# Histogram halves nine to every four gather chunks, and the first record chunk's position chains ahead of its block load

## The chip, the cores and the metric

One core of a Trainium2 chip runs the whole kernel in one launch. The metric is the device time of that launch in microseconds (us). Times with two decimals below are places on the clock of one profiled execution, counted from its first instruction.

## What is computed

The reference is a stack of four graph layers with a layer norm ahead of each, on 12,500 nodes of 64 features and 212,500 edges sorted by destination. Only the first layer's edge work and what is derived from the edge lists matter here:

```
edge_features = x[src] * (1 + coef * edge_weight)          # layer 0, both directions of each edge
pooled = relu(edge_features @ pool_w.T + pool_b)
agg    = segment_max(pooled, dst)                          # runs of equal dst
cnt    = segment_sum(1, node)                              # edges of each node, by dst and by src
seg_sum, seg_max = segment_sum / segment_max(edge data, src)   # layer 3 and others need the edges in order of src
```

The edges come sorted by dst. For everything that is summed or maximised by src the kernel sorts them by src itself: it counts the edges of every node (a histogram), turns the counts into start rows, and then writes each edge's record into its place.

## The kernel before

The edges are padded to 1664 tiles of 128 (`TILES`), which makes 208 chunks (`NCH`) of two halves of four tiles (`KC`); the loops run over 52 rounds (`NIT`) of four chunks. Nodes are 98 blocks of 128 (`NJ`). Each engine runs its own instruction list in order; semaphores tie them together. Three stretches follow one another and concern the change.

**Pass 1, the gathers.** GpSimd (POOL) issues eight indirect gathers a chunk, `G<-node_table` (L821), into one of four slots of `G`, and needs the chunk's indices (SP's `IDX` load, L592) and the slot's release (`g_used`). VectorE (DVE) scales the chunk (`pre1`, L2067 and L2069), then builds the one-hot rows of two half chunks (`onehots`, L2045: 16 instructions a half), with the running maximum of the chunk before between them (`scan1`, L2052). TensorE (PE) turns the chunk (`fwd`, L956), adds each half's one-hots into three histograms that stand open in two PSUM banks (`hist`, L1065: 8 matmuls a half), and turns the scanned chunk back (`back`, L965). ScalarE (ACT) does the Relu and the copy out (L1565, L1492), and at every second chunk issues two writes of zeros, one into `fill_rows` and one into `adj` (`zeroes`, L1557 and L1552). SP also writes the chunk out (L553).

**Between the passes.** After the last chunk PE closes the histograms (L1083). DVE copies and sums them (L2097 to L2102), PE adds the row offsets (L1088), DVE makes start rows (L2105 to L2111), PE turns them to one node a row (L1093), and DVE works out each node's rows (L2114 to L2137; the signal `rows_ready` is L2138). POOL waits for that signal and then issues 98 indirect writes `fill_rows<-T` (L836), one for each node block. When all have landed (`filled`) SP reads one node number (L620, issued earlier), copies that node's table row into `fill_rows` (L624), waits for it (L625), and starts pass 2.

**Pass 2, the records.** SP loads a chunk's block of `fill_rows` (L633), every second chunk its masks (L547), and its attributes (L642). `fwd2` on PE (L1157) turns the block, DVE scans it (`scan2`, L2052), PE turns it back (`back2`, L1165), and ACT makes messages of it (L1613), of which the last four of a chunk are made in the first half of the next chunk's chain. Beside that runs the position chain, two halves a chunk (`chain`, L1138 to L1151, with `turn` L1117 and `pairs` L1127): PE looks up where each edge goes, ACT copies counters and turned one-hots (L1608, L1602), DVE makes one-hots (L2155), compares (`same`, L2163), reads the look-up (`look`, L2172) and stores the positions (`pos`, L2182). ACT also fills four columns of the record (`payload`, L1594 to L1596). POOL waits for attributes, payload, messages and positions of a chunk and then issues eight indirect writes `records<-RT,IDX` (L851). PE's list begins with `fwd2(0, 0)`, so the first position chain stands behind the first block load. After the fourth chunk ACT issues one strided write of `dinv` to memory (L1650).

What comes behind (the cells of an adjacency matrix, L895, and the layers that read it) starts when the last record has landed.

Of the kernel before, what the change touches and what calls it, by code (L numbers as in the profile page):

```python
# [32 lines left out]
ALU = mybir.AluOpType  # L33
# [34 lines left out]
def gnn_kernel(nc, n_nodes, n_edges, a, out):  # L68
# [40 lines left out]
    with ctx:  # L109
# [337 lines left out]

        def dbc(ap, n):
            return bass.AP(tensor=ap.tensor, offset=ap.offset, ap=[[0, n], [1, ap.shape[-1]]])
# [10 lines left out]
        def dve_at(what):  # L460
            return sem("dve_at"), DVE_AT.index(what) + 1

        def pe_at(what):
            return sem("pe_at"), PE_AT.index(what) + 1

# [27 lines left out]
        def _(sp):  # L493
# [308 lines left out]
        def _(pool):  # L802
# [30 lines left out]
            pool.wait_ge(sem("fill_zero"), 16 * NCH // 2)  # L833
            pool.wait_ge(*dve_at("rows_ready"))
# [114 lines left out]
        def _(pe):  # L949
# [119 lines left out]
            def step1(it, i, first):  # L1069
                c = it * 4 + i  # L1070
                fwd(i, Gs[:, i % 2, :], c, sem("gs_ready"), c + 1)
                hist(c * 2, 0)
                if not (first and i == 0):
                    back((i - 1) % 4, c - 1, c - 1)
                hist(c * 2 + 1, 1)
            for i in range(4):
                step1(0, i, True)
            for it in range(1, NIT):
                for i in range(4):
                    step1(it, i, False)  # L1080
            back(3, NCH - 1, NCH - 1)
            for b, h in ((0, 0), (0, 1), (1, 0)):
                pe.matmul(hist_of(b, h), ident[:, 0:NJ], HC[:, 0, :], start=False, stop=True,  # L1083
                          skip_group_check=True).then_inc(sem("hist_sum"), 1)


            pe.wait_ge(*dve_at("row_sums"))
            pe.matmul(bank(6)[0:NJ, 0:2], below[0:NJ, 0:NJ], hoff[0:NJ, :], start=True, stop=True).then_inc(sem("pe_at"), 1)  # L1088


            pe.wait_ge(sem("starts_ready"), 3)
            for i in range(4):
                t = pe.transpose(bank(7)[:, i * NJ:(i + 1) * NJ], HC[0:NJ, i, :], ident[0:NJ, 0:NJ])  # L1093
            t.then_inc(sem("pe_at"), 1)
# [391 lines left out]
        def _(act):  # L1486
# [80 lines left out]
            def step1(it, i, first):  # L1567
                if i % 2 == 0:
                    zeroes(it * 4 + i)
                relu1(i, it * 4 + i)  # L1570
                if not (first and i == 0):
                    rcopy(it, (i - 1) % 4, it * 4 + i - 1, (it if i else it - 1) * 16 if not first else 0)
            for i in range(4):
                step1(0, i, True)

            zeroes(4)
            relu1(0, 4)
            rcopy(0, 3, 3, 0)
            for i in range(1, 4):
                step1(1, i, False)  # L1580
            for it in range(2, NIT):
                for i in range(4):
                    step1(it, i, False)
            rcopy(NIT - 1, 3, NCH - 1, (NIT - 1) * 16)
            root(2)
# [61 lines left out]
            for i in range(4):  # L1647
                step2(0, i, True, False)
# [271 lines left out]
        def _(dve):  # L1920
# [160 lines left out]
            def step1(it, i, first):  # L2081
                c = it * 4 + i
                pre1(it, i)
                onehots(c * 8, 0, c * 2, 4)
                if not (first and i == 0):
                    scan1(it if i else it - 1, (i - 1) % 4, first and i == 1)
                onehots(c * 8 + 4, 1, c * 2 + 1, 4)
            for i in range(4):
                step1(0, i, True)
            for it in range(1, NIT):  # L2090
                for i in range(4):
                    step1(it, i, False)
            scan1(NIT - 1, 3, False)


            dve.wait_ge(sem("hist_sum"), 3)
            then(dve.tensor_copy(HC[0:NJ, 0, :], bank(5)[0:NJ, 0:P]))  # L2097
            then(dve.tensor_copy(HC[0:NJ, 4, :], bank(4)[0:NJ, 0:P]))
            then(dve.tensor_tensor(HC[0:NJ, 1, :], HC[0:NJ, 4, :], bank(4)[0:NJ, P:2 * P], ALU.add))
            for i in range(2):  # L2100
                then(dve.tensor_tensor_scan(HC[0:NJ, 2 + i, :], ones[0:NJ, :], HC[0:NJ, i, :], 0.0, ALU.mult, ALU.add))
                then(dve.tensor_copy(hoff[0:NJ, i:i + 1], HC[0:NJ, 2 + i, P - 1:P]))  # L2102
            dve.sem_inc(sem("dve_at"), 1)
            dve.wait_ge(*pe_at("row_offs"))
            then(dve.tensor_copy(hoff[0:NJ, :], bank(6)[0:NJ, 0:2]))  # L2105
            for i in range(2):
                then(dve.tensor_tensor(HC[0:NJ, 2 + i, :], HC[0:NJ, 2 + i, :], HC[0:NJ, i, :], ALU.subtract))
                dve.tensor_scalar(HC[0:NJ, 2 + i, :], HC[0:NJ, 2 + i, :], hoff[0:NJ, i:i + 1], None, ALU.add)\
                   .then_inc(sem("starts_ready"), 1)
            dve.wait_ge(sem("starts_ready"), 2)  # L2110
            dve.tensor_tensor(HC[0:NJ, 4, :], HC[0:NJ, 4, :], HC[0:NJ, 3, :], ALU.add).then_inc(sem("starts_ready"), 1)  # L2111
            dve.wait_ge(*pe_at("starts_t"))
            for i in range(2):
                dve.tensor_copy(cnt[i][:, :], bank(7)[:, i * NJ:(i + 1) * NJ])  # L2114
                then(dve.tensor_copy(beg[i][:, :], bank(7)[:, (2 + i) * NJ:(3 + i) * NJ]))
            dve.sem_inc(sem("dve_at"), 1)
# [7 lines left out]
            for i in range(2):  # L2124
# [8 lines left out]
            row_of(None, beg[0][:, :], nb[:, :])  # L2133

            then(dve.tensor_scalar(na[:, :], has[0][:, :], float(-(1 << 22)), float(1 << 22), ALU.mult, ALU.add))
            then(dve.tensor_tensor(nb[:, :], nb[:, :], na[:, :], ALU.add))
            then(dve.tensor_copy(begrow[:, :], nb[:, :]))  # L2137
            dve.sem_inc(sem("dve_at"), 1)  # L2138
            then(dve.tensor_scalar(nb[:, :], cnt[1][:, :], 1.0, None, ALU.max))
            then(dve.reciprocal(rcnt[:, :], nb[:, :]))  # L2140
            then(dve.tensor_scalar(pen2[:, :], span[1][:, :], BIG, -BIG, ALU.mult, ALU.add))
            dve.tensor_scalar(nb[:, :], cnt[0][:, :], 1.0, None, ALU.add).then_inc(sem("root_in"), 1)
            dve.wait_ge(sem("root_out"), 2)
            then(dve.reciprocal(dinv[:, :], na[:, :]))


# [48 lines left out]
            def step2(it, i, first, last):  # L2195
# [4 lines left out]
                if not (first and i == 0):  # L2200
                    look(h - 1, c - 1, (i - 1) % 4, 1)
                    pos(it if i else it - 1, (i - 1) % 4)
# [13 lines left out]
            for i in range(4):  # L2216
                step2(0, i, True, False)
# [604 lines left out]
```

## Time and profile before

| | us |
|---|---|
| median of three runs (lowest, highest) | 10030.97 (10025.64, 10036.65) |
| span of the profiled execution | 10045.0 |
| gathers of pass 1 (L821), first to last start | 95.3 to 2226.3 |
| writes `fill_rows<-T` (L836), first to last start | 2254.3 to 2379.1 |
| record writes of pass 2 (L851), first to last start | 2403.7 to 4538.3 |
| POOL busy | 5365.3 (53%) |

The profiled execution is 14 us longer than the median of the unprofiled runs. Shares of busy time are means over stages with different limits, so the stretch from 2200 to 2480 us has to be read by itself: which engine waits there, and for whom. The columns of each view are told where its first rows stand below.

### The profile page before, as it was taken

Reading aid. Unit: us, or ns where it says so; the run is one execution under the profiler, and the core shown is the slowest. Engines: PE = TensorE matmul, PEld = TensorE weight load, DVE = VectorE, ACT = ScalarE, POOL = GpSimd, SP = SyncE. Lnnn points to the kernel's source line nnn. Section 1 sums busy time; section 2 is a strip of 40 time slices with the busy share of each in tenths; the row PEclk is TensorE's granted clock in tenths of the full one; section 3 lists DMA queues with packets and bytes.
Section 4 is the critical chain, followed back from the end, with each engine's and each line's share of the span. In section 5 each row is a group of like instructions: output and inputs, shape, how many; then the busy total and the mean of one; then the engine's idle time right before and its main releaser. Section 6 shows DMA issues by size and latency. Waiting matters only on the chain.

```text
span 10045.0 us, 151649 instructions
## 1 busy us (share of the span) xinstructions
PE 7038.4 (70%) x44130; PEld 5753.6 (57%) x44130; DVE 7051.9 (70%) x18516; ACT 4855.4 (48%) x7947; POOL 5365.3 (53%) x5426
## 2 busy tenths in 40 slices
PE   3444444443888878870666667994899999998998
PEld 2333333332666667660445555662589898896777
DVE  6777777773666666662558777773688787787777
ACT  1111111112555555550542336883688787785777
POOL 4777777766777777775777777777000000000220
PEclk6555555556777776775776888997999999998999
DMA  4555555543333333339995896763788888886999
GB/s 146 172 168 169 166 174 168 168 153 55 93 93 93 93 92 94 93 88 44 267 265 121 193 215 174 204 195 87 193 277 278 250 280 255 272 281 177 208 212 201
DMA packets 2774801, 1739.57 MB, mean 173 GB/s; under 512 B 1804711, under 2 KB 2613389, under 8 KB 2773941
## 3 DMA queue, kind: packets, MB, share of 16 engines
q1 hardware_dynamic: 2434740, 1298.35, 51.5%
q10 hardware_dynamic: 165920, 277.72, 7.7%
q0 software_dynamic: 173408, 154.46, 6.8%
q8 instruction: 370, 6.06, 0.3%
q14 instruction: 363, 2.97, 0.1%
HBM read 1065.70 MB, written 506.69 MB: 157 GB/s over the span
## 4 chain that ended last, share of the span: by engine, by line
POOL 41%; issue 21%; PE 18%; DMA 9%; DVE 5%; ACT 4%; SPq 1%; POOLq 0%; ACTq 0%; DVEq 0%
POOL adj L895 16%; POOL records L851 12%; PE PS L1289 12%; POOL G L821 12%; DMA raw_f<-adj 3%; DMA pair_raw<-adj 3%; PE PS L1479 2%; ACT ring_f L1777 1%; DMA G<-node_table,IDX 1%; DMA IDX<-in_src_q 1%; ACT ring_f L1900 1%; DVE OH L2045 1%; POOL AG L869 1%; DMA records<-RT,IDX 1%; PE PS L1143 1%
## 5 line engine op out<-in xcount | busy, mean ns | idle before, releaser
L895 POOL DMA_INDIRECT adj<-OH,EA x1664 | 1646.8, 990 | 590.2 <-issue 590.2
L821 POOL DMA_INDIRECT G<-node_table,IDX x1664 | 1625.2, 977 | 600.8 <-issue 590.1
L851 POOL DMA_INDIRECT records<-RT,IDX x1664 | 1614.6, 970 | 544.5 <-issue 497.4
L1289 PE MATMUL PS<-ring_f,terms_r 128*128 128x448 f32 x8232 | 1706.3, 368 | 15.5 <-DVE ring_f L2540 8.9
L2540 DVE CAST ring_f<-raw_f 128x1792 fp32r<-128x1792 uint8 x1323 | 1409.0, 1092 | 378.7 <-DMA raw_f<-adj 247.6
L1777 ACT CAST ring_f<-raw_f 128x1792 fp32r<-128x1792 uint8 x882 | 1467.6, 1691 | 379.7 <-DMA raw_f<-adj 262.8
L1289 PEld LDWEIGHTS PS<-ring_f,terms_r 128*128 128x128 f32 x8232 | 1539.6, 188 | 170.9 <-ACT ring_f L1777 20.4
L1143 PE MATMUL PS<-R 98*128 98x128 f32 x3328 | 989.8, 390 | 0.0
L2052 DVE TENSOR_TENSOR_SCAN S<-M,S,PS 128x512 f32<-128x512 bf16 x621 | 791.3, 1274 | 233.1 <-ACT PS L1666 213.1
L1065 PE MATMUL PS<-OH 128*98 128x128 bf16 x3328 | 453.7, 317 | 632.3 <-DVE OH L2045 632.3
L913 POOL DMA_INDIRECT HC<-node_table,srow x21 | 34.4, 1636 | 1534.9 <-issue 1534.9
L2428 DVE SCALAR_TENSOR_TENSOR AG<-AG,PS 128x1792 bf16<-128x1792 uint8 x294 | 592.3, 2020 | 361.8 <-DMA AG<-adj 220.5
L2045 DVE TENSOR_SCALAR OH<-iota_b,AG 128x128 bf16<-128x128 bf16 (+1 forms) x4480 | 838.5, 287 | 0.0
L1065 PEld LDWEIGHTS PS<-OH 128*98 128x98 bf16 x3328 | 365.8, 199 | 799.0 <-DVE OH L2045 799.0
L2163 DVE TENSOR_TENSOR L<-PS,below 128x512 bf16<-128x512 f32 x416 | 285.5, 686 | 733.4 <-PE PS L1127 721.5
L1565 ACT ACTIVATE PS<-PS,poolb 128x512 f32<-128x512 f32 x208 | 137.7, 662 | 1253.5 <-PE PS L956 1201.0
L932 POOL DMA_INDIRECT ends_b<-runs_e,endrow_src x98 | 147.0, 1500 | 1061.6 <-PE PS L1301 548.9
L1143 PEld LDWEIGHTS PS<-R 98*128 98x128 f32 x3328 | 711.8, 264 | 0.0
L1141 PE MATMUL PS<-OH 128*98 128x128 bf16 x1664 | 473.6, 285 | 315.1 <-ACT R L1608 313.1
L1479 PE MATMUL PS<-ring_f,terms_r 128*128 128x448 f32 x2744 | 609.7, 377 | 74.6 <-DVE ring_f L2754 32.8
L1900 ACT CAST ring_f<-pair_raw 128x1792 fp32r<-128x1792 uint8 x343 | 572.1, 1693 | 176.2 <-PE PS L1479 110.7
L956 PE MATMUL PS<-ident,RT 128*128 128x128 f32 x832 | 232.1, 435 | 596.8 <-DVE RT L2069 595.0
(405 smaller groups left out, 14432.0 us busy)
## 6 DMA issues: line engine op xcount, KB each, us to landing
raw_f<-adj SPq DMA_DIRECT2D x2205, 224.0 KB, 3.7
adj<-Z ACTq DMA_DIRECT2D x105, 1568.0 KB
AG<-adj SPq DMA_DIRECT2D x735, 224.0 KB
G<-records SPq DMA_DIRECT2D x624, 128.0 KB
M<-same_dst SPq DMA_DIRECT2D x416, 128.0 KB
fill_rows<-Z ACTq DMA_DIRECT2D x104, 512.0 KB, 2.9
runs_l<-R SPq DMA_DIRECT2D x208, 256.0 KB
G<-fill_rows SPq DMA_DIRECT2D x208, 256.0 KB
```

Of the source, the lines that this page charges most:

```text
L821: pool.indirect_dma_start(G[:, i, q * D:(q + 1) * D], None, table, bass.IndirectOffsetOnAxis(ap=IDX[:, i, q:q + 1], axis=0)).then_inc(sem( ...
L851: pool.indirect_dma_start(rec, bass.IndirectOffsetOnAxis(ap=IDX[:, i, q:q + 1], axis=0), RT[:, i, q, :], None).then_inc(sem(f"scattered{i} ...
L895: pool.indirect_dma_start(adj_cells, bass.IndirectOffsetOnAxis(ap=CELL[:, at:at + 1], axis=0), VAL[:, at:at + 1], None).then_inc(sem(f"cel ...
L1065: t = pe.matmul(hist_of(b, k % 2 if b == 0 else 0), OH[:, s, 2 * b, k, 0:NJ], OH[:, s, 2 * b + 1, k, :], start=False, stop=False, skip_gro ...
L1143: t = pe.matmul(bank(6 + x)[:, k * P:(k + 1) * P], OHTs[0:NJ, x, k * P:(k + 1) * P], Cs[0:NJ, k, :], start=False, stop=True, skip_group_ch ...
L1289: m = pe.matmul(half_of(x, h)[:, c, :], stat, RINGF[q % NR][:, h * QW + c * HW:h * QW + (c + 1) * HW], start=K == 0, stop=False, skip_grou ...
L1479: m = pe.matmul(half_of(0, h)[:, c, :], stat, RINGF[n % NE][:, h * QW + c * HW:h * QW + (c + 1) * HW], start=p == 0, stop=p == AB - 1, ski ...
L1777: act.copy(RINGF[q % NR][:, :], RAWF[q % NW][:, :]).then_inc(sem("conv_a"), 1)
L1900: act.copy(RINGF[n % NE][:, :], raw[:, 0:2 * QW, K % 2]).then_inc(sem("conv_a"), 1)
L2045: t = dve.tensor_scalar(OH[:, s, d, k, 0:w], iota_b[:, 0:w], key(d, q + k), None, ALU.is_equal)
L2052: return dve.tensor_tensor_scan(S[:, i % 2, :], mask, data, init, op0, op1)
L2540: dve.tensor_copy(RINGF[q % NR][:, :], RAWF[q % NW][:, :]).then_inc(sem("conv_d"), 1)
```

## The change

- The histogram runs ahead of the gathers: chunk c takes the halves `HLO[c]` to `HLO[c + 1]`, nine to every four chunks instead of eight, so that the 416 halves are done at chunk 184 and `CH` is 185. A third half in a chunk stands behind the scan, with the second.
- The steps between the passes become functions that the loop of pass 1 calls: `hist_closed` at chunk `CH`, `starts_by_row` at `CH + 1`, `row_offsets` and `starts_in_all` at `CH + 2`, `starts_turned` and `starts_by_node` at `CH + 3`, `rows_of_nodes` at `CH + 4` and `CH + 5`, `first_rows` at `CH + 6` (with ACT's square root behind it), `degrees` at `CH + 7`. PE's small results go to free columns of banks 4 and 5 instead of banks 6 and 7.
- ACT writes the zeros of `fill_rows` at every chunk of the first half of the pass instead of every second chunk of the whole; those of `adj` stay where they were.
- SP reads the node number and copies its table row three quarters through pass 1; POOL waits for that copy before the 98 writes, and SP no longer does after them.
- The first record chunk's two position chains stand ahead of `fwd2(0, 0)` on PE, ahead of its scan on DVE (one-hots of four halves, `same` of three, `look` of two, `pos`) and ahead of its messages on ACT. Its messages 0 to 3 then stand between its chain and the next chunk's; messages 4 to 7 stay in the first half of chunk 1.

```diff
+        HLO = [min(2 * NCH, c * 9 // 4) for c in range(NCH + 1)]
+        CH = HLO.index(2 * NCH)
...
+                    if it == NIT * 3 // 4:
+                        sp.dma_start(dh[0:1, 0:1], a["dst_ext"][:, H + 1:H + 2]).then_inc(sem("dh_then_v"), 16)
+                        sp.wait_ge(sem("dh_then_v"), 16)
+                        node_h = sp.value_load(dh[0:1, 0:1], min_val=0, max_val=NP - 1)
+                        sp.wait_ge(sem("fill_zero"), 16 * NCH // 2)
+                        sp.dma_start(fill64[1:2, :], table[bass.ds(node_h, 1), :]).then_inc(sem("fill_b"), 16)
...
-            sp.dma_start(dh[0:1, 0:1], a["dst_ext"][:, H + 1:H + 2]).then_inc(sem("dh_then_v"), 16)
-            sp.wait_ge(sem("dh_then_v"), 16)
-            node_h = sp.value_load(dh[0:1, 0:1], min_val=0, max_val=NP - 1)
             sp.wait_ge(sem("filled"), 16 * NJ)
-            sp.dma_start(fill64[1:2, :], table[bass.ds(node_h, 1), :]).then_inc(sem("fill_b"), 16)
-            sp.wait_ge(sem("fill_b"), 16)
+            sp.wait_ge(sem("fwd"), N2)
...
             pool.wait_ge(sem("fill_zero"), 16 * NCH // 2)
+            pool.wait_ge(sem("fill_b"), 16)
             pool.wait_ge(*dve_at("rows_ready"))
...
+            def step1(c):
+                if c == CH + 2:
+                    row_offsets()
+                if c == CH + 3:
+                    starts_turned()
+                fwd(c % 4, Gs[:, c % 2, :], c, sem("gs_ready"), c + 1)
+                for h in range(HLO[c], min(HLO[c] + 1, HLO[c + 1])):
+                    hist(h, h % 2)
+                if c:
+                    back((c - 1) % 4, c - 1, c - 1)
+                for h in range(HLO[c] + 1, HLO[c + 1]):
+                    hist(h, h % 2)
+                if c == CH:
+                    hist_closed()
...
-            fwd2(0, 0)
             turn(0, 0)
             pairs(0, 0)
-            for i in range(4):
+            chain(0, 0, 0, False)
+            chain(0, 0, 1, False)
+            fwd2(0, 0)
+            back2(0, 0)
+            fwd2(0, 1)
+            for i in range(1, 4):
                 step2(0, i, False)
...
             def zeroes(c):
-                act.dma_start(fv[:, bass.ds(c * CE, 2 * CE)], zero_rows[:, 0:2 * CE]).then_inc(sem("fill_zero"), 16)
-                adj_zero(c * (P // 2))
+                if c < NCH // 2:
+                    act.dma_start(fv[:, bass.ds(2 * c * CE, 2 * CE)], zero_rows[:, 0:2 * CE]).then_inc(sem("fill_zero"), 16)
+                if c % 2 == 0:
+                    adj_zero(c * (P // 2))
...
+            act.wait_ge(sem("fwd"), N2)
             payload(0, 0, True)
             oht_copy(0, 0)
-            for i in range(4):
+            half(0, 0, 0, None, None, False)
+            payload(0, 1, True)
+            half(0, 0, 1, None, None, False)
+            act.wait_ge(sem("back2"), 1)
+            messages(0, 0, 0)
+            messages(0, 0, 2)
+            for i in range(1, 4):
                 step2(0, i, True, False)
...
+            def step1(c):
+                pre1(c // 4, c % 4)
+                for h in range(HLO[c], min(HLO[c] + 1, HLO[c + 1])):
+                    onehots(h * KC, h % 2, h, 4)
+                if c:
+                    scan1((c - 1) // 4, (c - 1) % 4, c == 1)
+                for h in range(HLO[c] + 1, HLO[c + 1]):
+                    onehots(h * KC, h % 2, h, 4)
+                if c == CH + 1:
+                    starts_by_row()
+                if c == CH + 2:
+                    starts_in_all()
...
             onehots2(0, 0)
             onehots2(1, 1)
             same(0, 0)
-            for i in range(4):
+            onehots2(2, 2)
+            same(1, 1)
+            look(0, 0, 0, 0)
+            onehots2(3, 3)
+            same(2, 0)
+            look(1, 0, 0, 1)
+            pos(0, 0)
+            scan2(0, 0, True)
+            for i in range(1, 4):
                 step2(0, i, True, False)
```

## Rows read from the trace of the kernel before

**Rows 1.** The page's chain that ended last: shares of the span, by line.
```profile
POOL adj L895 16%; POOL records L851 12%; PE PS L1289 12%; POOL G L821 12%; DMA raw_f<-adj 3%; DMA pair_raw<-adj 3%; PE PS L1479 2%; ACT ring_f L1777 1%; DMA G<-node_table,IDX 1%; DMA IDX<-in_src_q 1%; ACT ring_f L1900 1%; DVE OH L2045 1%; POOL AG L869 1%; DMA records<-RT,IDX 1%; PE PS L1143 1%
```

**Rows 2.** Groups by line, 400 to 2200: xcount | busy us, mean ns | idle before.
```profile
L821 POOL DMA_INDIRECT G<-node_table,IDX x1408 | 1372.2, 975 | 429.2 <-issue 419.1 <-DMA IDX<-in_src_q 9.1 <-DVE RT L2067 0.9
...
L2067 DVE TENSOR_TENSOR RT<-G,EA 128x512 f32<-128x512 f32 x176 | 121.7, 691 | 431.3 <-DMA G<-node_table,IDX 431.3
```

**Rows 3.** Timeline of one chunk in pass 1: start, us, engine, line, count, [idle before].
```profile
2199.70 0.69 DVE L2067 TENSOR_TENSOR RT<-G,EA 128x512 f32<-128x512 f32 x1 [3.09 <-DMA G<-node_table,IDX]
2200.60 1.34 POOL L821 DMA_INDIRECT G<-node_table,IDX  x1 [0.30 <-issue]
...
2204.85 1.36 DVE L2045 TENSOR_SCALAR OH<-iota_b,AG 128x98 bf16<-128x98 bf16 x8
2205.98 0.94 POOL L821 DMA_INDIRECT G<-node_table,IDX  x1 [0.30 <-issue]
2206.75 0.73 DVE L2045 TENSOR_SCALAR OH<-iota_b,AG 128x128 bf16<-128x128 bf16 x4
```

**Rows 4.** Timeline of the hand-over from the gathers to the 98 writes.
```profile
2226.34 0.94 POOL L821 DMA_INDIRECT G<-node_table,IDX  x1 [0.30 <-issue]
...
2254.26 1.02 POOL L836 DMA_INDIRECT fill_rows<-T,begrow  x1 [26.98 <-DVEq L2138]
```

**Rows 5.** Stretch of the start rows' arithmetic: us, DVE busy (x instructions), PE clock, DMA.
```profile
2241.30:2256.10 14.80, 11.40 (x43) 0.61 0.07 20
```

**Rows 6.** Timeline from the last of the 98 writes to the first record write.
```profile
2379.14 0.98 POOL L836 DMA_INDIRECT fill_rows<-T,begrow  x1 [0.31 <-issue]
2381.47 0.63 SPq L624 DMA_DIRECT2D fill_rows<-node_table  x1
2383.41 0.37 SPq L633 DMA_DIRECT2D G<-fill_rows  x1
...
2386.60 1.09 PE L1157 MATMUL PS<-ident,G 128*128 128x128 f32 x4 [139.07 <-issue]
...
2390.05 1.21 DVE L2052 TENSOR_TENSOR_SCAN S<-M,PS 128x512 f32<-128x512 bf16 x1
...
2395.94 0.31 PE L1138 MATMUL PS<-OH,L 128*128 128x128 bf16 x1
...
2398.73 0.74 ACT L1613 ACTIVATE RT<-PS,EA 128x64 f32<-128x64 f32 x2
...
2402.03 0.74 ACT L1613 ACTIVATE RT<-PS,EA 128x64 f32<-128x64 f32 x2
...
2403.68 0.97 POOL L851 DMA_INDIRECT records<-RT,IDX  x1 [23.56 <-ACT RT L1596]
```

**Rows 7.** Stretches: us, busy PE, PEld, DVE, ACT, POOL; PE's clock, DMA share, GB/s.
```profile
2380.00:2400.00 20.00, 11.55 (x71) 9.98 (x71) 7.08 (x29) 5.09 (x21) 0.12 (x1) 0.54 0.53 119
2400.00:2420.00 20.00, 16.06 (x150) 12.86 (x149) 18.39 (x98) 13.34 (x57) 12.63 (x13) 1.00 0.23 66
```

**Rows 8.** Timeline of ACT and POOL, 2420 to 2443: the `dinv` write and who waits.
```profile
2420.48 0.39 ACTq L1650 DMA_DIRECT2D dinv_n<-dinv  x1
...
2442.63 0.22 ACT L1594 ACTIVATE RT<-AG 128x8 f32<-128x8 f32 x1 [16.90 <-DMA records<-RT,IDX]
...
2422.82 0.97 POOL L851 DMA_INDIRECT records<-RT,IDX  x1 [0.30 <-issue]
```

**Rows 9.** Waits of POOL, 2440 to 2475, then 2480 to 4538: total us, times, longest.
```profile
POOL records L851 <- ACT RT L1613: 14.7, 2, 7.8
...
POOL records L851 <- ACT RT L1613: 8.2, 27, 0.3
```

**Rows 10.** Waits of POOL from 4540 to 7000.
```profile
POOL adj L895 <- issue: 582.6, 1639, 83.2
```

**Rows 11.** Stretch in pass 1, columns as in rows 7; and the page's row of ACT's queue.
```profile
400.00:600.00 200.00, 86.62 (x472) 62.89 (x472) 152.52 (x689) 24.36 (x39) 152.76 (x156) 0.50 0.51 163
...
q10 hardware_dynamic: 165920, 277.72, 7.7%
```

More of the change, by code:

```diff
@@ L1094, in _, with hist_closed, row_offsets @@
-            t.then_inc(sem("pe_at"), 1)
+            def hist_closed():
+                for b, h in ((0, 0), (0, 1), (1, 0)):
+                    pe.matmul(hist_of(b, h), ident[:, 0:NJ], HC[:, 0, :], start=False, stop=True,
+                              skip_group_check=True).then_inc(sem("hist_sum"), 1)
+            def row_offsets():
+                pe.wait_ge(*dve_at("row_sums"))
+                pe.matmul(bank(5)[0:NJ, P:P + 2], below[0:NJ, 0:NJ], hoff[0:NJ, :], start=True, stop=True).then_inc(sem("pe_at"), 1)
@@ L1096, in count_of @@
+            for c in range(NCH):
+                step1(c)
+            back(3, NCH - 1, NCH - 1)
             def count_of(h):
@@ L1565, in relu1 @@
                 act.activation(bank(6 + i % 2), bank(i % 2), ACT.Relu, bias=poolb[:, 0:1]).then_inc(sem("pt_free"), 1)
[L1567 to L1583, printed above, removed]
+            def step1(c):
+                zeroes(c)
+                relu1(c % 4, c)
+                if c:
+                    rcopy(c // 4, (c - 1) % 4, c - 1, (c - 1) // 4 * 16)
+                if c == CH + 6:
+                    root(2)
+            for c in range(NCH):
+                step1(c)
             rcopy(NIT - 1, 3, NCH - 1, (NIT - 1) * 16)
-            root(2)
             def payload(it, i, first):
@@ L2079, in scan1 @@
                 scan(i, n, bank(6 + i % 2), ALU.mult, ALU.max, first).then_inc(sem("scanned"), 1)
[L2081 to L2116, printed above, removed]
+            def starts_by_row():
+                dve.wait_ge(sem("hist_sum"), 3)
+                then(dve.tensor_copy(HC[0:NJ, 0, :], bank(5)[0:NJ, 0:P]))
+                then(dve.tensor_copy(HC[0:NJ, 4, :], bank(4)[0:NJ, 0:P]))
+                then(dve.tensor_tensor(HC[0:NJ, 1, :], HC[0:NJ, 4, :], bank(4)[0:NJ, P:2 * P], ALU.add))
+                for i in range(2):
+                    then(dve.tensor_tensor_scan(HC[0:NJ, 2 + i, :], ones[0:NJ, :], HC[0:NJ, i, :], 0.0, ALU.mult, ALU.add))
+                    then(dve.tensor_copy(hoff[0:NJ, i:i + 1], HC[0:NJ, 2 + i, P - 1:P]))
+                dve.sem_inc(sem("dve_at"), 1)
@@ new lines, in starts_in_all @@
+            def starts_in_all():
+                dve.wait_ge(*pe_at("row_offs"))
+                then(dve.tensor_copy(hoff[0:NJ, :], bank(5)[0:NJ, P:P + 2]))
+                for i in range(2):
+                    then(dve.tensor_tensor(HC[0:NJ, 2 + i, :], HC[0:NJ, 2 + i, :], HC[0:NJ, i, :], ALU.subtract))
+                    dve.tensor_scalar(HC[0:NJ, 2 + i, :], HC[0:NJ, 2 + i, :], hoff[0:NJ, i:i + 1], None, ALU.add)\
+                       .then_inc(sem("starts_ready"), 1)
+                dve.wait_ge(sem("starts_ready"), 2)
+                dve.tensor_tensor(HC[0:NJ, 4, :], HC[0:NJ, 4, :], HC[0:NJ, 3, :], ALU.add).then_inc(sem("starts_ready"), 1)
@@ L2118, in row_of, with starts_by_node @@
+            def starts_by_node():
+                dve.wait_ge(*pe_at("starts_t"))
+                for i in range(2):
+                    dve.tensor_copy(cnt[i][:, :], starts_of(i))
+                    then(dve.tensor_copy(beg[i][:, :], starts_of(2 + i)))
+                dve.sem_inc(sem("dve_at"), 1)
             def row_of(dst, e, w):
@@ L2122, in row_of, with rows_of_nodes @@
                 return w
-            for i in range(2):
+            def rows_of_nodes(i):
                 then(dve.tensor_scalar(has[i][:, :], cnt[i][:, :], 1.0, None, ALU.min))
@@ L2141, in _, with first_rows @@
[L2141 to L2144, printed above, removed]
+            def first_rows():
+                row_of(None, beg[0][:, :], nb[:, :])
+                then(dve.tensor_scalar(na[:, :], has[0][:, :], float(-(1 << 22)), float(1 << 22), ALU.mult, ALU.add))
+                then(dve.tensor_tensor(nb[:, :], nb[:, :], na[:, :], ALU.add))
+                then(dve.tensor_copy(begrow[:, :], nb[:, :]))
+                dve.sem_inc(sem("dve_at"), 1)
+                then(dve.tensor_scalar(nb[:, :], cnt[1][:, :], 1.0, None, ALU.max))
+                then(dve.reciprocal(rcnt[:, :], nb[:, :]))
+                then(dve.tensor_scalar(pen2[:, :], span[1][:, :], BIG, -BIG, ALU.mult, ALU.add))
+                dve.tensor_scalar(nb[:, :], cnt[0][:, :], 1.0, None, ALU.add).then_inc(sem("root_in"), 1)
@@ new lines, in degrees, with step1 @@
+            def degrees():
+                dve.wait_ge(sem("root_out"), 2)
+                then(dve.reciprocal(dinv[:, :], na[:, :]))
+            def step1(c):
+                pre1(c // 4, c % 4)
+                for h in range(HLO[c], min(HLO[c] + 1, HLO[c + 1])):
+                    onehots(h * KC, h % 2, h, 4)
+                if c:
+                    scan1((c - 1) // 4, (c - 1) % 4, c == 1)
[5 more added lines that the diff above has]
+                    starts_in_all()
+                if c == CH + 3:
+                    starts_by_node()
+                if c == CH + 4:
+                    rows_of_nodes(0)
+                if c == CH + 5:
+                    rows_of_nodes(1)
+                if c == CH + 6:
+                    first_rows()
+                if c == CH + 7:
+                    degrees()
@@ L2147, in onehots2 @@
+            for c in range(NCH):
+                step1(c)
+            scan1(NIT - 1, 3, False)
             def onehots2(h, s):
@@ L2199, in step2 @@
                 scan2(it, i, first and i == 0)
-                if not (first and i == 0):
+                if not (first and i == 1):
                     look(h - 1, c - 1, (i - 1) % 4, 1)
```

33 lines of the change are left out of this document (7 added, 26 removed).

## The prediction

> **What bounds the kernel now.** I read the page's chain first: POOL's three sets of indirect transfers (L821, L851, L895) hold the largest places in it beside PE's late layers [rows 1]. So the question for each stretch is whether POOL or something else decides, and that is read from POOL's idle time.
>
> In pass 1 POOL decides. Over 1408 gathers it was busy 1372.2 us and idle 429.2, of which 419.1 is "issue", the 0.30 us between any two of its transfers; only 0.9 us is waiting for DVE [rows 2]. DVE on the other hand idled 431.3 us in 176 chunks for the gathered data [rows 2], about 2.45 us a chunk. A chunk takes 8 x (1372.2 + 429.2) / 1408 = 10.24 us.
>
> Then POOL stands still twice. Its last gather starts at 2226.34, its first `fill_rows` write at 2254.26 [rows 4]: 26.98 us in which the last chunk's histogram, the sums and the start rows run one after the other on PE and DVE. Its last `fill_rows` write starts at 2379.14 and the first record write at 2403.68, 23.56 us of idle time [rows 6], in which a node row is copied, a block is loaded and three halves of a position chain run.
>
> In pass 2 POOL decides again: from 2480 on it waits 8.2 us for ACT in 27 pieces of at most 0.3, no more than its usual gap [rows 9]. Only between 2440 and 2475 it stood twice for longer, 14.7 us in all [rows 9]. Behind pass 2 the next long wait of POOL is one of 83.2 us for the cells [rows 10], and the cells are computed from the landed records. So what moves the last record write moves the end by as much.
>
> **Part 1, the histogram and the start rows.** Removed is POOL's wait at 2254.26. With `rows_ready` and the node copy signalled earlier, the first write follows the last gather after the usual 0.30: at 2226.34 + 0.94 + 0.30 = 2227.58 instead of 2254.26, **26.7 us**. What hides the work is the rest of pass 1: `first_rows` stands at chunk 191, 16 chunks or 164 us ahead of the last. The new wait on POOL for the node copy has the 98 writes behind it; the copy is issued after chunk 159, some 490 us earlier.
>
> Moved onto DVE's path are the extra halves. A half is 16 instructions, from 2204.85 to 2206.75 + 0.73 = 2207.48, 2.63 us [rows 3]. A chunk's DVE work runs from 2199.70 to there, 7.78 us, so a chunk of three halves takes 10.4 and the mean is 7.78 + 2.63 / 4 = 8.44, under POOL's 10.24. The one long chunk in four runs over by 0.2 us, against 2 us of slack in its neighbours and three slots of `G` ahead. Cost nothing; with that cover gone, the excess over 10.24 would be paid 185 times.
>
> The start rows' arithmetic now runs beside gathers: 43 instructions, 11.40 us of DVE [rows 5]. What does such work do to POOL? In the one case shown the gather that meets `pre1` took 1.34 instead of 0.94 us, 0.40 for 1.4 us of DVE, while gathers beside the one-hots stay at 0.94 [rows 3]. The mean of 975 ns is this once a chunk. The first `fill_rows` write shows the second case: beside small f32 operations it took 1.02 [rows 4], against 0.98 later [rows 6], so 0.04. Bounds: 0 and 11.4; I take **1.0 us lost**, nearest to the second case for most of the instructions and to the first for the nine with two inputs in SBUF.
>
> The Trainium skill, page "SBUF — State Buffer", section "Who interferes with whom", says more: DVE's copy, cast and `tensor_scalar` can go into a mode in which they hold the port pair they share with GpSimd, and the other one blocks for the whole instruction; a DVE operation with two SBUF inputs contends only with GpSimd's reads. The second half of it agrees with the 1.34 us beside `pre1` [rows 3]; the first half doesn't show in the 0.94 us beside the `tensor_scalar` one-hots. By the rule taken whole, the loss would be the 11.4 us.
>
> SP's node read and copy, moved to chunk 159, hold its queue for some 4 us (L624 to L633 was 1.94 us of it [rows 6]); behind it stands the index load of chunk 160, which has about two chunks of time. The zeros of `fill_rows` come at twice the rate in the first half: by the mean of ACT's queue, 7.7% of 10045 us for 277.72 MB, the extra 26 MB are some 73 us of DMA time within 104 chunks (1065 us), which lifts the share from 0.51 to about 0.58 [rows 11]. Nothing is late by that.
>
> **Part 2, the first block.** The node copy leaves this path: SP issues the block load at 2381.47 instead of 2383.41 [rows 6]. The position chain of chunk 0 (2 halves) runs during the 126 us of the 98 writes. On the path stay, in the clock of before and with its durations [rows 6]: load to `fwd2` 3.19, so 2384.66; `fwd2` 1.09, 2385.75; scan 1.21, 2386.96 (the masks are issued 0.4 us behind the block and have landed); `back2`, the same four transposes as `fwd2`, 1.09, 2388.0; ACT's messages 0 to 3, two pieces of 0.74, 2389.5, and two counter copies, 2390.0. PE's chain for chunk 1 waits there. From such a point in a half (2395.94 + 0.31) to the end of its second message pair (2398.73 + 0.74) before took 3.2 us: 2393.3. POOL started 0.91 us behind the end of the last message (2402.03 + 0.74 to 2403.68): 2394.2. Against 2403.68 that is **9.5 us**. The row names L1596 as releaser, but that payload belongs to a later chunk; the message is the one that was late. I take 9.3, since PE has less to do around its start and its clock, 0.54 in the first stretch (near the 1.2 GHz level) and 1.00 in the next (2.4 GHz) [rows 7], may rise later. Bounds: 1.9, if only the node copy is saved, and 11.5, if the half of chunk 1 were hidden as well (2392.2).
>
> **Part 3, what is late next.** The two stalls at chunks 4 and 5 come from the strided `dinv` write at 2420.48: the last write of chunk 1 was issued at 2422.82 and landed at 2442.63, and the payload of chunk 5 waits for it [rows 8]. Less the usual 0.30 the two stalls are 14.1 us [rows 9]. In the new kernel the `dinv` write keeps its place in ACT's list. Before, it came 16.8 us after the first record write. Now one more half of the chain runs at the low clock, so it comes perhaps 1.5 us later after it, and the last write of chunk 1 (19.1 us after the first) is still caught. Then the stall ends that much later: **1.5 us lost**. Bounds: nothing at 16.8 again or 3 lost; if the write misses chunk 1, about 12 gained.
>
> **Sum** on the profiled execution: 26.7 - 1.0 + 9.3 - 1.5 = 33.5 us, 10045.0 to 10011.5. The median of the runs is 14 us lower; I take the same difference off it: 10031.0 - 33.5 = **9997.5 us**, 0.33% faster.
>
> **Rivals.**
> - *The dinv write falls behind chunk 1's last record write* (it needs 3 us more delay than I give it). Then chunk 5's payload isn't held, chunk 2's is, one chunk further from POOL, and most of 14.1 us goes. Saving 33.5 + 13.5 = 47, 9984. For it: the margin is 2 or 3 us. Against it: ACT's list is the same and three and a half of its five halves run at the same clock.
> - *DVE holds POOL during the start rows* (the page's rule taken whole): 10.4 us more are lost, saving 23.1, 10008. Against it: 0.94 beside the one-hots [rows 3], 1.02 beside f32 work [rows 4].
> - *The chain ahead of the load brings nothing* because chunk 1's chain is what the first record write waits for at the low clock: only the node copy is saved, 26.7 - 1.0 + 1.9 - 1.5 = 26, 10005. Against it: two of three halves are gone.
> - *DVE becomes the bound of pass 1, slower.* The place is the chunk of three halves: if the third half waits for PE's histogram of the first (two slots of one-hots), its 2.63 us turn longer and the mean step goes over 10.24. It decides from there; at 10.5 us a step, 185 x 0.26 = 48 us are lost against 33.5 saved, 10045. Against it: the mean of 8.44 leaves 1.8 us, and PE's 8 matmuls of a half are under way while DVE scans.
> - *No change* would need the start rows to come after the last gather anyway, or POOL's wait to turn up elsewhere in full; 164 us of cover speak against it.
>
> **How the numbers follow.** Forecast 0.64, `dinv` behind chunk 1 0.17, DVE holding POOL 0.06, chain without gain 0.05, slower DVE 0.04, and 0.04 for a gain lost behind pass 2 in the layers. 0.2% (20 us) is about what a measurement of this kernel can tell from no change. Forecast, `dinv` and most of the two smaller savings lie beyond it: faster 0.88; part of the small ones and of the last, same 0.08; slower 0.04. The range takes in the `dinv` rival with 3 us to spare, 9981, and the port rival with 2, 10010.
>
> **What would show it.** Right: POOL's gap between L821 and L836 near 0.3 us; the gap before the first L851 near 14 us; L821 still at 975 ns; two stalls near 7 us at chunks 4 and 5. Wrong: waits of L821 for DVE or the index load, gathers above 1 us in the last 20 chunks, or a stretch from the last record write to the end that is longer than before.

## The result and the profile after

The changed kernel took 10000.21 us in the median of six runs (9986.09 to 10010.72); the kernel before, measured beside it, 10036.12 (six runs, 10025.64 to 10040.48). The ratio is 0.9968, with a 95% interval of 0.9957 to 0.9980: some 36 us faster. Forecast were 9997.5, within 9981 to 10010.

The profiled execution spans 9998.6 us, 46.4 less than before, of which 36.1 lie ahead of the last record write. POOL's marks, by the first and last starts of its lines:

| start, us | before | after | earlier by |
|---|---|---|---|
| last gather | 2226.3 | 2226.2 | 0.1 |
| first `fill_rows` write | 2254.3 | 2227.4 | 26.8 |
| first record write | 2403.7 | 2367.9 | 35.8 |
| last record write | 4538.3 | 4502.2 | 36.1 |
| first write of the cells (L895, now L905) | 4746.8 | 4710.7 | 36.1 |
| last write of the cells | 7030.8 | 6996.6 | 34.2 |
| end of the span | 10045.0 | 9998.6 | 46.4 |

From the last cell write to the end the profiled executions of all the kernels below, whose code is the same there, took 2992 to 3027 us. Some 12 us of the 46.4 come from that stretch, less than it differs by from execution to execution, and nothing ties them to the edit.

Pass 1, the group of the gathers from 400 to 2200 (columns as in [rows 2]); its mean is 972 ns, 975 before:

```profile
L830 POOL DMA_INDIRECT G<-node_table,IDX x1411 | 1371.4, 972 | 430.0 <-issue 422.7 <-DMA IDX<-in_src_q 6.7 <-DVE RT L2088 0.6
```

The timeline of the changed kernel at POOL's two former gaps, answering to [rows 4, 6], and at the `dinv` write, answering to [rows 8]:

```profile
2226.20 0.94 POOL L830 DMA_INDIRECT G<-node_table,IDX  x1 [0.30 <-issue]
2227.45 1.02 POOL L846 DMA_INDIRECT fill_rows<-T,begrow  x1 [0.30 <-issue]
...
2229.71 0.69 DVE L2088 TENSOR_TENSOR RT<-G,EA 128x512 f32<-128x512 f32 x1 [7.71 <-DMA G<-node_table,IDX]
...
2352.55 0.98 POOL L846 DMA_INDIRECT fill_rows<-T,begrow  x1 [0.31 <-issue]
2354.72 0.36 SPq L642 DMA_DIRECT2D G<-fill_rows  x1
...
2357.56 1.11 PE L1174 MATMUL PS<-ident,G 128*128 128x128 f32 x4 [109.19 <-DMA G<-fill_rows]
...
2359.57 1.22 DVE L2073 TENSOR_TENSOR_SCAN S<-M,PS 128x512 f32<-128x512 bf16 x1 [110.04 <-DMA M<-same_dst]
...
2360.85 1.11 PE L1182 MATMUL PS<-ident,S 128*128 128x128 f32 x4 [2.18 <-DVE S L2073]
...
2362.00 1.29 ACT L1627 ACTIVATE RT<-PS,EA 128x64 f32<-128x64 f32 x4 [115.58 <-PE PS L1182]
...
2366.21 0.74 ACT L1627 ACTIVATE RT<-PS,EA 128x64 f32<-128x64 f32 x2
...
2367.87 0.97 POOL L861 DMA_INDIRECT records<-RT,IDX  x1 [14.33 <-ACT RT L1610]
...
2385.45 0.38 ACTq L1671 DMA_DIRECT2D dinv_n<-dinv  x1
...
2409.37 0.22 ACT L1608 ACTIVATE RT<-AG 128x8 f32<-128x8 f32 x1 [18.67 <-DMA records<-RT,IDX]
...
2410.70 0.60 SPq L642 DMA_DIRECT2D G<-fill_rows  x1
...
2418.78 0.96 POOL L861 DMA_INDIRECT records<-RT,IDX  x1 [10.43 <-ACT RT L1627]
...
2422.46 1.12 PE L1174 MATMUL PS<-ident,G 128*128 128x128 f32 x4 [2.98 <-DMA G<-fill_rows]
...
2432.14 0.97 POOL L861 DMA_INDIRECT records<-RT,IDX  x1 [3.44 <-ACT RT L1627]
```

What to see: POOL goes from the last gather to the first `fill_rows` write in its usual 0.30 us. Its second gap is 14.33 us instead of 23.56, and inside it each step waits for the one before: block load, turn, masks, scan, turn back, messages 0 to 3, the first half of chunk 1's chain, messages 4 to 7. The two stalls at chunks 4 and 5 are still there, 10.43 and 3.44 us.

### The profile page after: what moved, and what is told of

The parts are those of the page before. It is cut to its first block, busy times and chain, and to the rows that moved or that the text cites. A ratio compares the mean times of both kernels' runs of the same rounds, so it can differ in the third digit from the quotient of the medians.

```text
span 9998.6 us, 151650 instructions
## 1 busy us (share of the span) xinstructions
PE 7038.7 (70%) x44130; PEld 5768.6 (58%) x44130; DVE 7044.7 (70%) x18516; ACT 4858.1 (49%) x7947; POOL 5366.4 (54%) x5426
## 4 chain that ended last, share of the span: by engine, by line
POOL 43%; PE 23%; issue 20%; DMA 6%; DVE 4%; ACT 2%; SPq 1%; POOLq 0%; DVEq 0%; ACTq 0%
POOL adj L905 16%; PE PS L1310 15%; POOL G L830 13%; POOL records L861 12%; PE PS L1500 3%; DMA pair_raw<-adj 2%; DMA raw_f<-adj 2%; PE PS L1290 1%; POOL fill_rows L846 1%; DMA G<-node_table,IDX 1%; POOL AG L879 1%; ACT ring_f L1921 1%; DVE OH L2066 1%; DMA records<-RT,IDX 1%; DMA IDX<-in_src_q 1%
## 5 line engine op out<-in xcount | busy, mean ns | idle before, releaser
L905 POOL DMA_INDIRECT adj<-OH,EA x1664 | 1648.1, 990 | 590.3 <-issue 590.3
L1627 ACT ACTIVATE RT<-PS,EA 128x64 f32<-128x64 f32 x1664 | 604.9, 430 | 115.6 <-PE PS L1182 115.6
```

Source lines behind the costliest of these rows:

```text
L905: pool.indirect_dma_start(adj_cells, bass.IndirectOffsetOnAxis(ap=CELL[:, at:at + 1], axis=0), VAL[:, at:at + 1], None).then_inc(sem(f"cel ...
```

## The experiments

Kernels that are the same up to a point reach it at places that differ by some microseconds (first to last gather took 2124 to 2137 us in the nine profiled executions), so edits are judged by POOL's gaps, which repeat more closely (14.0 to 14.3 us ahead of the first record write in the five kernels with the change's order there), and by repeated timed runs where a time is claimed. The first four kernels below were timed once each: 10000.24, 10031.72, 10001.21 and 10013.15 us, beside 10044.95 for one run of the kernel before.

### Each half of the change alone

First, the changed kernel with the chains put back behind the block load. PE's part of the edit is shown; ACT's and DVE's lists are put back likewise:

```diff
+            fwd2(0, 0)
             turn(0, 0)
             pairs(0, 0)
-            chain(0, 0, 0, False)
-            chain(0, 0, 1, False)
-            fwd2(0, 0)
-            back2(0, 0)
-            fwd2(0, 1)
-            for i in range(1, 4):
+            for i in range(4):
                 step2(0, i, False)
...
```

> The changed kernel with the first record chunk's chains put back behind its block load on PE, DVE and ACT; the histogram ahead and the early node copy stay. Theory (the two gains add, each at its own gap of POOL): the first fill_rows write stays at 2227.5 us, 26.8 earlier than before; the gap before the first record write grows from 14.3 to about 21.6 us (23.56 less the node copy's 1.94), so the last record write comes at about 4510, 28.7 earlier than before instead of 36.1. Rival (the chain ahead brings nothing because the half chain of chunk 1 at the low clock sets the time anyway): the gap stays at 14 to 15 us and the last record write at 4502.

Its block load, and POOL's writes that had waited:

```profile
2350.26 0.36 SPq L642 DMA_DIRECT2D G<-fill_rows  x1
...
2369.35 0.97 POOL L861 DMA_INDIRECT records<-RT,IDX  x1 [20.27 <-ACT RT L1606]
...
2419.62 0.96 POOL L861 DMA_INDIRECT records<-RT,IDX  x1 [9.73 <-ACT RT L1623]
...
2434.01 0.97 POOL L861 DMA_INDIRECT records<-RT,IDX  x1 [4.48 <-ACT RT L1623]
```

The gap is 20.27 us, 5.9 more than with the chains ahead (7.3 expected). The last record write came at 4503.1, not at 4510, for the most part because this execution's gathers took 4.1 us less than those of the changed kernel (2126.2 against 2130.3 from first to last start); that is the scatter named above and says nothing on the edit.

Second, the kernel before with only the chains moved ahead, again PE's part:

```diff
-            fwd2(0, 0)
             turn(0, 0)
             pairs(0, 0)
+            chain(0, 0, 0, False)
+            chain(0, 0, 1, False)
+            fwd2(0, 0)
+            back2(0, 0)
+            fwd2(0, 1)
...
```

> The kernel before with nothing but the first record chunk's chains moved ahead of its block load; histogram, zeros and node copy as before. Theory: POOL's wait of 26.98 us ahead of the first fill_rows write stays; the gap before the first record write falls from 23.56 to about 16.3 us (14.3 and the node copy's 1.94), so the last record write comes about 7.1 us earlier than before, at 4531. Rival: the gap stays above 21 us because the message half of chunk 1 is what is waited for.

POOL's waits from 2200 to 2480 in this kernel (total us, times, longest):

```profile
POOL fill_rows L836 <- DVEq L2148: 27.2, 1, 27.2
POOL records L851 <- ACT RT L1600: 16.5, 1, 16.5
POOL records L851 <- ACT RT L1617: 13.1, 2, 9.0
```

Its block load and first record write:

```profile
2390.63 0.37 SPq L633 DMA_DIRECT2D G<-fill_rows  x1
...
2403.79 0.98 POOL L851 DMA_INDIRECT records<-RT,IDX  x1 [16.50 <-ACT RT L1600]
```

The wait ahead of the `fill_rows` writes is back at 27.2 us, and the second gap is 16.5 (16.3 expected). The last record write didn't come at 4531 as expected but at 4539.9, 1.6 us later than in the kernel before: this execution's gathers took 5.8 us more (2136.8 against 2131.0), and the gain of 7 us is seen in the gap alone.

So the parts add. The histogram ahead is worth the 26.7 us of the first gap. In the second, the node copy shows in the way from the last `fill_rows` write to the block load, 4.27 us before and 2.17 in the changed kernel: 2.1 us. The chains show in the way from there to the first record write: 20.27 us before and 19.09 in the first of these two kernels, 13.16 in the second and 13.15 in the changed one, so 5.9 to 7.1 us. The 1.2 us between the two kernels without the chains ahead go with PE's clock, which reached the upper of its two levels sooner in the first: granted were 0.68 in the mean over its gap, 0.61 over that of the kernel before, and 0.50 throughout that of the changed kernel. The rival that the chain ahead brings nothing falls. Both kernels kept the two stalls at chunks 4 and 5, 13 to 14 us in sum.

### Does DVE's small f32 work hold POOL?

```diff
+                if c >= CH + 8:
+                    for _ in range(3):
+                        rows_of_nodes(1)
```

> The changed kernel with the node-row arithmetic of the second list done three more times in each chunk from chunk 193 to 207: 15 x 24 small f32 instructions of DVE, some 85 us of DVE time beside POOL's gathers, in time that DVE has free; results unchanged. Theory (such work hardly holds POOL, 0.04 us a transfer and less): the last 15 chunks' gathers stay below 1.02 us in the mean and the last gather moves by under 5 us. Rival (the rule of the Trainium skill's page SBUF - State Buffer, Who interferes with whom, taken whole: a tensor_scalar or copy in a two-port mode blocks POOL for its whole length, and most of these are such): POOL loses more than half of the 85 us, gathers at 1.35 us or more in the mean, and the last gather 40 to 85 us later.

The same stretch, 2060 to 2215, in the changed kernel and in this one: first the stretch (us, PE, PEld, DVE, ACT, POOL busy; clock, DMA share, GB/s), then the group of the gathers.

```profile
2060.00:2215.00 155.00, 33.50 (x120) 21.48 (x120) 41.89 (x55) 19.00 (x31) 118.44 (x121) 0.50 0.44 141
...
L830 POOL DMA_INDIRECT G<-node_table,IDX x121 | 119.4, 986 | 36.9 <-issue 36.0 <-DMA IDX<-in_src_q 0.9
```

```profile
2060.00:2215.00 155.00, 33.87 (x122) 21.48 (x120) 124.00 (x360) 19.59 (x32) 117.50 (x124) 0.50 0.45 143
...
L830 POOL DMA_INDIRECT G<-node_table,IDX x124 | 118.9, 959 | 37.8 <-issue 36.9 <-DMA IDX<-in_src_q 0.9
```

82 us of DVE work were added, and the last gather started at 2226.2 in both kernels. The two means, 986 and 959 ns, don't tell what that work did, since they go by how often a gather starts beside `pre1`: twelve gathers of the first stretch took over 1.1 us and three of the second, each beside `pre1`. The gathers that no `pre1` instruction overlaps tell it. They took 944 ns in the mean in the changed kernel (98 of them) and 946 here (94, the longest 991), so 82 us of such work cost POOL 0.2 us. The rival, more than half of the 85 us, is refuted for these operations.

It is DVE that pays. The timeline of this kernel shows some of its operations at twice their length, and below it stand all of two of them from 2060 to 2226 (count, then least, median and greatest ns):

```profile
2102.73 0.94 POOL L830 DMA_INDIRECT G<-node_table,IDX  x1 [0.31 <-issue]
...
2103.06 0.21 DVE L2143 CAST endrow_src<-nb 128x98 int32<-128x98 f32 x1
2103.30 0.41 DVE L2136 TENSOR_SCALAR has_src<-cnt_src 128x98 f32<-128x98 f32 x1
...
2103.75 0.26 DVE L2137 TENSOR_TENSOR na<-beg_src,cnt_src 128x98 f32<-128x98 f32 x1
...
2103.98 0.95 POOL L830 DMA_INDIRECT G<-node_table,IDX  x1 [0.30 <-issue]
2104.04 0.21 DVE L2139 TENSOR_SCALAR nb<-na 128x98 f32<-128x98 f32 x1
```

```profile
L2136 DVE TENSOR_SCALAR has_src<-cnt_src x41: 186/404/407, 2089.7 to 2225.9; 128x98 f32<-128x98 f32 x41
...
L2139 DVE TENSOR_SCALAR nb<-na x40: 211/212/214, 2090.3 to 2224.1; 128x98 f32<-128x98 f32 x40
```

L2136 took 0.41 us here and 0.21 in the kernel before (L2125 there), where POOL stood still; it began while the gather from 2102.73 to 2103.67 was running and ended with it. Of its 41 executions 39 began during a gather, all in its last 0.38 us, and took 0.26 to 0.41 us. L2139 is a `tensor_scalar` of the same size; all 40 of it began during a gather too, 0.48 us or more ahead of its end, and stayed at 0.21. The Trainium skill (page "SBUF — State Buffer", section "Who interferes with whom") says of the modes that a `tensor_scalar` can enter that whichever of the two issues first keeps the shared ports for its whole instruction and the other blocks. With POOL first, the trace agrees for L2136 and not for L2139; which mode either was in isn't shown.

### How many halves fit into a chunk?

```diff
-        HLO = [min(2 * NCH, c * 9 // 4) for c in range(NCH + 1)]
+        HLO = [min(2 * NCH, c * 12 // 4) for c in range(NCH + 1)]
```

> The changed kernel with twelve halves to every four chunks instead of nine (three a chunk), so that the histogram is done at chunk 139. Theory (a chunk costs DVE 7.78 us and 2.63 for a third half, POOL 10.24): DVE's chunk is 10.41 us and it becomes the bound by 0.17 us a chunk while the histogram lasts; POOL waits for DVE (g_used), and the last gather comes 15 to 25 us later than in the changed kernel, less some 20 us of run ahead in three slots of G. Rival 1 (the third half also waits for PE's histogram of the first): the chunk is over 11 us and the last gather 100 us later. Rival 2 (DVE has more cover than that): no wait and no delay.

Stretch 300 to 1000 of this kernel, and POOL's waits from 95 to 1500; then where some of DVE's instructions start in one chunk:

```profile
300.00:1000.00 700.00, 378.20 (x2207) 280.56 (x2208) 697.63 (x3517) 85.98 (x138) 531.77 (x552) 0.50 0.58 196
...
POOL G L830 <- DMA IDX<-in_src_q: 1.2, 4, 0.3
...
906.54 0.67 DVE L2088 TENSOR_TENSOR RT<-G,EA 128x512 f32<-128x512 f32 x1
907.25 0.69 DVE L2090 TENSOR_TENSOR RT<-RT,EA 128x512 f32<-128x512 f32 x1
907.86 1.45 DVE L2066 TENSOR_SCALAR OH<-iota_b,AG 128x98 bf16<-128x98 bf16 x8
...
911.60 1.50 DVE L2066 TENSOR_SCALAR OH<-iota_b,AG 128x98 bf16<-128x98 bf16 x8
...
916.69 0.68 DVE L2088 TENSOR_TENSOR RT<-G,EA 128x512 f32<-128x512 f32 x1
```

DVE is busy 697.63 of 700 us, and POOL never waits for it; the last gather started at 2225.8 against 2226.2. A chunk of three halves takes DVE 916.69 - 906.54 = 10.15 us, the two halves behind the scan 916.69 - 911.60 = 5.09, so 2.55 each, and a chunk of two halves 7.60. The forecast's 10.24 us for POOL's eight gathers are more than that. From chunk 20 to 135 both engines kept the same pitch of 10.16 us, POOL at 965 ns a gather instead of 981; which of the two sets it there isn't shown. Twelve halves to four chunks stand at the edge, and nine stand far from it. The second rival held: DVE has more cover than the forecast gave it.

### The stalls at chunks 4 and 5

The changed kernel again, as a base on the chip of the two kernels that follow:

> The changed kernel as it is, as the base for the two that follow on the same chip. Theory: 0.9965 of the kernel before; POOL's gaps 0.3 us ahead of the first fill_rows write, 14 us ahead of the first record write, and two stalls of together 11 to 14 us at chunks 4 and 5.

It took 10013.95 us in the median of six runs, 0.9965 of the kernel before (0.9952 to 0.9977), which took 10053.16 beside it (nine runs); the first pair gave 0.9968. Then the strided `dinv` write moved ahead of the first payload, so that it runs beside the 98 `fill_rows` writes:

```diff
             act.wait_ge(sem("fwd"), N2)
+            act.wait_ge(sem("oh_ready"), 2 * NCH + 1)
+            act.dma_start(dinv_n.rearrange("o (j p) -> (o p) j", p=P), dinv[:, :], allow_slow_non_contiguous=True).then_inc(sem("dinv_out"), 16)
             payload(0, 0, True)
...
-            act.wait_ge(sem("oh_ready"), 2 * NCH + 1)
-            act.dma_start(dinv_n.rearrange("o (j p) -> (o p) j", p=P), dinv[:, :], allow_slow_non_contiguous=True).then_inc(sem("dinv_out"), 16)
             for it in range(1, NIT - 1):
```

> The changed kernel with ACT's strided dinv write moved ahead of the first record chunk's payload, so that it runs while POOL issues the 98 fill_rows writes. Theory (that write alone holds back the record writes of chunk 1 and the block load of chunk 6): both stalls at chunks 4 and 5 go, 11 to 13 us, and the last record write comes that much earlier after the first; the 98 writes still land by their end, so the gap ahead of the first record write stays at 14 us. Rival (the four record slots fill up anyway, since ACT's payload of chunk 5 waits for chunk 1 to land, whatever else is on the queues): stalls of 5 us and more stay. Second rival: the write moves its harm to the 98 writes, and the gap ahead of the first record write grows by 5 us or more.

POOL's waits in pass 2 up to 2480, in the changed kernel of this base and in this one (total us, times, longest):

```profile
POOL records L861 <- ACT RT L1627: 14.5, 4, 8.4
POOL records L861 <- ACT RT L1610: 14.0, 1, 14.0
```

```profile
POOL records L861 <- ACT RT L1610: 14.2, 1, 14.2
POOL records L861 <- ACT RT L1627: 0.3, 1, 0.3
```

Both stalls are gone, and the gap ahead of the first record write didn't grow (14.2 us). The time is 9999.74 us (four runs, 9996.24 to 10001.92), 14.2 less than the base, whose six runs all took longer (10009.14 to 10019.35); it is 0.9950 of the kernel before (0.9933 to 0.9966).

What the write does to the queues stands in the DMA view of the changed kernel from 2384 to 2426 (queue: packets, MB, share of the 16 engines' time; then KB and us from issue to landing):

```profile
q10 hardware_dynamic: 12560, 0.05, 63.7%
...
dinv_n<-dinv ACTq DMA_DIRECT2D x1, 49.0 KB, 38.3
```

Its 49 KB go as some 12,500 packets, and they hold 63.7% of the engines' time in these 42 us; the write itself lands after 38.3. Moved ahead, it was issued at 2231.40 and landed after 33.4 us; the `fill_rows` writes from 2230 to 2275 took 8.3 us to land in the median, against 2.2 over all 98 in the changed kernel, and that cost nothing, since nobody waits for them until the block load at 2349.48, 118 us later.

Last, with the early `dinv` write, messages 4 to 7 of chunk 0 right behind messages 0 to 3:

```diff
-                half(c, i, 0, None if first and i == 0 else c - 1, (i - 1) % 4, False)
+                half(c, i, 0, None if first and i == 1 else c - 1, (i - 1) % 4, False)
...
             messages(0, 0, 2)
+            messages(0, 0, 4)
+            messages(0, 0, 6)
             for i in range(1, 4):
                 step2(0, i, True, False)
...
```

> As the one with the early dinv write, and ACT makes messages 4 to 7 of chunk 0 right behind its messages 0 to 3 instead of inside the first half of chunk 1's chain. Theory (POOL's first record write waits for that half chain): the gap ahead of the first record write falls from 14.3 to about 11.9 us (messages done at 2364.6 instead of 2366.95 on the clock of the changed kernel), and the time by the same 2.4 us. Rival (positions or attributes are as late as the messages): the gap stays above 13.5 us.

The timeline of this kernel, POOL's two writes that had waited and ACT's messages ahead of the second:

```profile
2358.65 0.97 POOL L861 DMA_INDIRECT records<-RT,IDX  x1 [11.72 <-ACT RT L1627]
...
2369.70 0.74 ACT L1627 ACTIVATE RT<-PS,EA 128x64 f32<-128x64 f32 x2
...
2371.34 0.97 POOL L861 DMA_INDIRECT records<-RT,IDX  x1 [2.81 <-ACT RT L1627]
```

The gap fell to 11.72 us as expected (11.9), and the time didn't: 10000.46 us against 9999.74. The 2.5 us won at chunk 0 are lost again at chunk 1 (2.81 less the usual 0.30): its last four messages, made in the first half of chunk 2's chain, end at 2370.44, and POOL follows 0.9 us later as before. The expected time left out what is late next. Both kernels with the early `dinv` write beat the changed one, and the messages add nothing to it.

## Why the prediction was right, step by step

- **Part 1, 26.7 us: right.** The first `fill_rows` write starts 26.8 us earlier, 0.30 behind the end of the last gather. The cover was enough, and what moved into pass 1 held nobody up: POOL's waits for the index load are 24 of at most 0.3 us (32 before), and the DMA share from 300 to 1000 is 0.57, where about 0.58 was forecast.
- **The 1.0 us for DVE's work beside the gathers: some 0.1.** From 1985 to 2085, where the start rows are made, the 62 gathers that meet no `pre1` took 946 ns in the mean, 0.13 us in all above the usual 944. Neither row that the 1.0 was taken from bears on this work. The 1.34 us of [rows 3] belongs to `pre1`, 512 columns wide with two inputs in SBUF, while the start rows' operations are 98 to 128 columns. The 1.02 of [rows 4] isn't DVE's doing: in the changed kernel the first `fill_rows` write takes 1.02 too, and DVE stood idle for 7.71 us up to 2229.71. Nor does the long gather come once a chunk: 0.40 us in one gather of eight would make a mean of 994 ns, and it is 975.
- **DVE's cost of a chunk was too high.** 7.78 and 2.63 us were taken from the first start to the last end. Consecutive operations overlap in the trace (`pre1`'s second ends at 907.25 + 0.69 = 907.94, the next starts at 907.86), so the pitch is 7.60 and 2.55. The mean at nine to four is 7.60 + 2.55 / 4 = 8.24 instead of 8.44, which changed nothing here; the price of a three-half chunk, 10.15 instead of 10.41, would have turned the verdict on twelve to four.
- **Part 2, 9.3 us: 9.2 measured** (23.56 to 14.33), and not quite by its steps. "The masks ... have landed" failed: the scan began at 2359.57, released by the masks, 0.9 us behind the end of `fwd2` (2357.56 + 1.11 = 2358.67). The block load made up for a part, 2.84 us from issue to PE instead of 3.19, and ACT's four messages took 1.29 instead of 1.48. So the last message ended 12.23 us behind the block load's issue (2354.72 to 2366.95) instead of 11.83; the 0.2 us taken off for PE covered half of that. POOL's 0.92 behind it is as forecast. PE's clock stayed at its lower level through the gap (0.50 from 2353.53 to 2367.87), as the step feared.
- **Part 3, 1.5 us lost: 0.8 gained; the step had the wrong end.** `dinv` came 17.6 us after the first record write (16.8 before, 18.3 forecast), and chunk 4 waited 2.6 us more (10.43 against 7.83). But chunk 5 waited 3.44 us instead of 6.84. The step took the two stalls for one wait, for chunk 1 to land, and the second has an end of its own, the block load of chunk 6. In both kernels it reached PE about when the `dinv` write landed (2459.13 against 2458.9 before, 2422.46 against 2423.8 now), and 9.68 us later came the stalled write of chunk 5. The line of the kernel before:

```profile
2459.13 1.11 PE L1157 MATMUL PS<-ident,G 128*128 128x128 f32 x4 [6.39 <-DMA G<-fill_rows]
```

That is 38.65 us behind the issue of `dinv`, against 37.01 in the changed kernel (2385.45 to 2422.46); why it was 1.6 us less there stays open. Without the usual 0.30 each the two stalls sum to 13.3 us against 14.1.

- **That the gain reaches the end: right.** 36.1 us at the last record write, 36.1 at the first cell write, and 35.9 between the medians. That the last two agree so closely is partly luck, since the interval of the ratio allows 20 to 43 us.
- **The rivals.** That `dinv` falls behind chunk 1's last write didn't happen: ACT found chunk 1 landed at 2409.37 only. The margin was 2.3 us before (2422.82 - 2420.48), and the write came 0.8 us later after the first record write than before, so about 1.5 were left. The one-hots didn't make POOL wait for DVE, not even at three halves a chunk. DVE holding POOL is refuted for the start rows' operations.

The errors didn't cancel in the saving: 1.0 us charged and hardly paid, 1.5 charged where 0.8 was gained, and about 0.7 the other way in the rest of the two passes, less than executions differ by. So the 33.5 us came out 2.6 short of the 36.1. In the time they partly did: the kernel before, timed beside the changed one, took 10036.12 instead of 10030.97, 5.2 us more than the forecast started from, and the larger saving took back half of that. So that 10000.21 came within 2.7 us of the 9997.5 is in part luck.

## What to carry to other kernels

Where the bounding engine waits between two of its loops, work that needs only an early part of the data can be run ahead by giving it a slightly higher rate than the loop that feeds it; the price is read from the other engine's pitch, start to start, and not from a first start to a last end. Moving an entry step ahead helps as far as the next step is ready: ask at each microsecond won what is late next, as chunk 1 showed. And look for a transfer of many small pieces next to a hand-over; here it cost by what stood behind it on the queues, and the same write was free 150 us earlier.

## What the runs showed that was not expected

- One strided write of 49 KB, some 12,500 packets, held back what was issued behind it: an indirect write by some 20 us (issued 2422.82, landed 2442.63 [rows 8]) and a block load of 256 KB, which took 11.8 us to PE in the changed kernel (2410.70 to 2422.46) instead of 2.84. It cost the changed kernel 14.2 us, some 40% of what the whole change gained.
- Beside POOL's gathers a DVE operation that starts in a gather's last 0.38 us waits for its end: 0.41 us instead of 0.21. Those that start earlier in it grew by 0.03 us at most in the work added. The opposite, POOL waiting for DVE, is large only with the wide `pre1`, up to 1.46 us for a gather instead of 0.94.
- The same code of the last stretch took 2992 to 3027 us, and the gathers 2124 to 2137. A gain of 7 us in one execution can't be read from its span, but from its gap it can.
